# A recommender kernel: the dense part takes its tiles in another order, its second layer inside the first's last tile, its last layer as a row, and one weight load moves from POOL to SyncE

## The chip, the cores and the metric

One Trainium2 chip, one of its cores. The time is device microseconds of one execution. TensorE is PE (PEld is its weight load), VectorE is DVE, ScalarE is ACT, GpSimd is POOL and SyncE is SP. SP, ACT and POOL can each issue DMA transfers; waits are on semaphores. The kernel before takes 1141.02 us, the median of 3 runs (1139.97 to 1141.79).

## The reference, cut to what matters

B is 512 users, L 200 history items, E 64. The attention over the history takes nearly all of the time; what is changed lies behind it.

```python
base = concat([user_g (6*64), item_g (8*64), ctx_g (4*64), u_num, i_num, c_num,   # 3*64
               hist_att, author_pool, tag_pool, target_video * hist_att,
               target_video - hist_att], axis=-1)                                 # 512 x 1664
xl = base
for k in range(3):
    xw = (xl * cross_w[k]).sum(-1, keepdims=True)
    xl = base * xw + cross_b[k] + xl
h = relu(base @ D1 + d1)        # 1664 -> 512
h = relu(h @ D2 + d2)           # 512 -> 256
deep = h @ D3 + d3              # 256 -> 256
out = (concat([xl, deep], -1) @ Wh + bh)[..., 0]
```

## The kernel before, in words

All engines run programs written out by hand, in order; only semaphores tie them together. There are two parts.

**The main loop.** 16 blocks of 16 user pairs. For each block POOL issues 50 indirect DMAs (`gather`, L415), each of which fetches 128 embedding rows into `emb`; PE transposes these (L524), runs the attention network (L536, L573, L582) and counts author and tag ids (L548); `pool_product` (L558) then makes the pooled embeddings. It reads `parts[0]` (the author table) in products 0 to 3 and `parts[1]` (the tag table) in products 4 to 7. `pl_ok` counts the products. The last one, which `pl_ok` 8 reports, comes after block 15. SP moves the scores of each block (`move_scores`, L377).

**The dense part.** `base`, 512 x 1664, is built in the memory of `parts[0]`, in 13 tiles of 128 features (`KT`). Tiles 0 to 8 are the 18 categorical embeddings, which POOL gathers after its last block: 68 indirect DMAs, four for each feature, in order of the features, so two features fill a tile and `cats_got[k]` reports it. Feature 6 is there already (`tv`). Tile 9 (`KNUM`) holds the numeric features, tile 10 (`KATT`) the attention result, tile 11 (`KPOOL`) the pooled embeddings, tile 12 (`KMIX`) the products with the target. PE takes tiles in the order of the tuple `ORDER`. For each: `base_tile` transposes four 128x128 pieces (L695), ACT copies the result into `baseT` (L965), and `deep1` multiplies it with a tile of D1 (L706: four products of 128x512 in f32, which the trace shows as eight). `base_tile(n)` stands ahead of `deep1(n-1)`, so the copy is hidden. In positions 3 to 6 the last block's attention weights are spread between them (`spread`, L598; two in a position). After all but the last tile come twelve narrow products of the cross layers (`cross`, L713), and then the last tile.

**D1 in two parts.** D1's first five tiles (`D1e`, tiles 0 to 4, `KE` is 5) lie behind `base` in the memory of `parts[0]` and are loaded by POOL (L445) ahead of its gathers. D1's other eight tiles (`D1l`, tiles 5 to 12) lie in the memory of `parts[1]`; SP loads them, D2, D3 and a broadcast of Wh (L390 to L393) when `pl_ok` is 8. All four transfers count on one semaphore, `ld_late`. PE asks for all four together, ahead of the tile that first needs D1l:

```python
for n in range(1, KT):
    if ORDER[n] >= KE:
        pe.wait_ge(ld_late, 64)
```

**The end.** Four outputs of `deep1` go through ACT (L970) into `g1`; D2's products (L757) are taken output by output, all four of `g1` for the first, then a small product for the cross sums (L762), then all four for the second; ACT (L973) makes `g2`; eight products with one column each (L768) give the last layer with users on partitions; DVE adds the cross part, PE transposes the 4 columns (L771), DVE copies (L1357), SP writes out (L395).

## Time and profile before

| | |
|---|---|
| time, median of 3 | 1141.02 us (1139.97 to 1141.79) |
| profiled execution | 1144.84 us, its span 1143.0 us |
| granted PE clock, mean | 0.971 |
| PE | 1048.8 us busy (92%) |
| POOL | 850.0 us busy (74%), 776 gathers of the main loop with a mean of 969 ns |
| ACT | 755.0 us (66%) |
| DVE | 622.0 us (54%) |
| dense part, from its first transpose to the last | 1061.79 to 1123.71 us |
| from there to the end | 1123.71 to 1143.0 us |

A POOL gather and the issue time behind it come to 1.25 us together, so POOL is occupied throughout although the page gives it 74%. The profiled execution's time is 1.8 us above its span.

### The profile page before, as it was taken

The page shows a single profiled execution, that of the slowest core. Times are in us where ns is not written, and L with a number is a line of the kernel's source. Part 1 is how long each engine was busy: PE and PEld are TensorE (multiplying, and loading weights), DVE is VectorE, ACT ScalarE, POOL GpSimd, SP SyncE. Part 2 cuts the span into 40 slices and gives each one's busy share as a digit, 9 for nine tenths or more (in the row PEclk, how much of TensorE's full clock was granted, in tenths as well). Part 3 has the DMA queues.
Part 4 walks back from the last instruction along what each step waited for, and adds up shares of the span by engine and source line. Part 5 has one row for each costly group of instructions (what it writes and reads, how often), then busy time and mean ns, then how long its engine had stood idle before and what let it go on. Part 6 is the DMA issues. An engine that isn't in the chain of part 4 may idle for free.

```text
span 1143.0 us, 24230 instructions
## 1 busy us (share of the span) xinstructions
PE 1048.8 (92%) x7362; PEld 706.1 (62%) x7362; DVE 622.0 (54%) x1756; ACT 755.0 (66%) x1812; POOL 850.0 (74%) x883
## 2 busy tenths in 40 slices
PE   2349999999999999999999999999999999999798
PEld 1236667666676667666766577656766676657443
DVE  6155664666556663766465545656365646555311
ACT  1468886788658884888577666767478758766111
POOL 7687777777777777777777777777777777777771
PEclk9879999999999999999999899999999999989899
DMA  9851111111111111111111111111111111115631
GB/s 169 82 138 24 27 29 29 44 29 46 29 46 26 45 29 45 29 44 29 28 29 28 29 30 28 29 29 28 31 28 28 29 29 29 28 27 73 133 26 8
DMA packets 52448, 47.57 MB, mean 42 GB/s; under 512 B 19233, under 2 KB 36866, under 8 KB 52178
## 3 DMA queue, kind: packets, MB, share of 16 engines
q0 software_dynamic: 28240, 29.94, 15.4%
q1 hardware_dynamic: 21562, 12.57, 4.3%
q10 hardware_dynamic: 2504, 3.33, 1.0%
q8 instruction: 69, 1.13, 0.4%
q14 instruction: 73, 0.60, 0.2%
HBM read 45.37 MB, written 3.23 MB: 43 GB/s over the span
## 4 chain that ended last, share of the span: by engine, by line
POOL 40%; PE 35%; issue 14%; DMA 6%; ACT 3%; ACTq 1%; DVE 1%; POOLq 0%; SPq 0%; DVEq 0%
POOL emb L415 37%; PE ps L573 12%; PE ps L536 6%; PE ps L548 6%; DMA embT<-in_L_rec_item_emb 5%; PE ps L706 3%; POOL parts L415 3%; PE ps L558 2%; PE ps L582 2%; PE ps L524 2%; PE ps L598 1%; ACT h L853 1%; ACT idT L834 1%; PE ps L757 1%; DMA Wn<-in_L_rec_bc 0%
## 5 line engine op out<-in xcount | busy, mean ns | idle before, releaser
L415 POOL DMA_INDIRECT emb<-spare,istage x776 | 751.7, 969 | 240.8 <-issue 234.8
L573 PE MATMUL ps<-h,A2s 128*128 128x400 f32 x1024 | 410.2, 524 | 7.5 <-ACT h L870 6.4
L853 ACT ACTIVATE h<-ps,qbias 128x200 f32<-128x200 f32 x1024 | 353.7, 433 | 77.6 <-PE ps L536 77.6
L1132 DVE TENSOR_TENSOR oh_lo<-ps,idT 100x1024 bf16<-100x1024 bf16 x256 | 176.4, 689 | 240.2 <-PE ps L548 231.6
L573 PEld LDWEIGHTS ps<-h,A2s 128*128 128x128 f32 x1024 | 180.1, 196 | 106.0 <-issue 23.3
L548 PEld LDWEIGHTS ps<-oh_hi,oh_lo 100*128 100x128 bf16 x2048 | 180.7, 130 | 92.7 <-issue 78.9
L548 PE MATMUL ps<-oh_hi,oh_lo 100*128 100x98 bf16 x2048 | 218.3, 286 | 16.3 <-ACT cnt L863 16.0
L536 PE MATMUL ps<-embT,wq 64*128 64x200 f32 x2048 | 215.9, 349 | 10.3 <-issue 9.3
L870 ACT ACTIVATE h<-ps,vecT 128x400 f32<-128x400 f32 x256 | 153.8, 601 | 85.6 <-PE ps L573 85.5
L536 PEld LDWEIGHTS ps<-embT,wq 64*128 64x128 f32 x2048 | 174.5, 191 | 47.7 <-issue 29.8
L863 ACT ACTIVATE cnt<-ps 128x392 bf16<-128x392 f32 x256 | 129.3, 505 | 59.9 <-PE ps L548 51.7
L1132 DVE TENSOR_TENSOR oh_hi<-ps,idT 100x784 bf16<-100x784 bf16 x256 | 141.9, 554 | 0.0
L1123 DVE SCALAR_TENSOR_TENSOR wq<-A1p,qT,ps 128x256 f32<-128x256 f32 x256 | 115.0, 476 | 49.3 <-PE ps L536 44.1
L1186 DVE CUSTOM_DVE_ANT_0 junk<-ps,embT 128x200 bf16<-128x200 f32 x256 | 83.0, 362 | 77.0 <-PE ps L598 77.0
L524 PE MATMUL ps<-ident,emb 128*128 128x128 f32 x400 | 71.5, 291 | 21.4 <-DMA emb<-in_L_rec_item_emb,istage 11.2
L524 PEld LDWEIGHTS ps<-ident,emb 128*128 128x128 f32 x400 | 46.6, 149 | 66.8 <-issue 42.3
L845 ACT ACTIVATE embT<-ps 128x512 f32<-128x512 f32 (+1 forms) x112 | 61.5, 549 | 13.0 <-PE ps L524 13.0
L558 PEld LDWEIGHTS ps<-parts,cnt 128*128 128x128 bf16 x784 | 64.9, 98 | 4.9 <-issue 4.1
L558 PE MATMUL ps<-parts,cnt 128*128 128x192 bf16 x784 | 66.0, 246 | 1.1 <-ACT cnt L863 1.1
L881 ACT ACTIVATE srow<-ps,a3c 128x400 f32<-128x400 f32 x64 | 38.0, 595 | 32.5 <-PE ps L582 32.5
L582 PE MATMUL ps<-h,A3s 128*32 128x400 f32 x512 | 56.8, 516 | 0.5
L706 PE MATMUL ps<-cnt,parts 128*128 128x512 f32 x104 | 48.9, 617 | 1.2 <-ACT cnt L965 1.2
(167 smaller groups left out, 501.5 us busy)
## 6 DMA issues: line engine op xcount, KB each, us to landing
emb<-spare,istage POOLq DMA_INDIRECT x776, 2.4
spare<-in_L_rec_item_emb ACTq DMA_DIRECT2D x8, 384.0 KB, 11.8
embT<-in_L_rec_item_emb SPq DMA_DIRECT2D x6, 448.0 KB, 22.1
cnt<-in_L_rec_item_emb SPq DMA_DIRECT2D x6, 448.0 KB
Sc<-srow SPq DMA_DIRECT2D x128, 3.1 KB
parts<-in_L_rec_D SPq DMA_DIRECT2D x1, 2048.0 KB, 11.9
parts<-in_L_rec_D POOLq DMA_DIRECT2D x1, 1280.0 KB, 6.7
parts<-in_L_rec_A SPq DMA_DIRECT2D x2, 256.0 KB, 6.7
```

The source lines that it names most:

```text
L415: pool.indirect_dma_start(out=dst, out_offset=None, in_=table, in_offset=bass.IndirectOffsetOnAxis(ap=idx, axis=0)).then_inc(done, 16)
L524: i = nc.tensor.transpose(ps[:, BTR, P * n:P * n + P], emb[:, c, :], ident[:, :])
L536: i = mm(ps[:, BZ1 + 2 * (j % 2) + h, L * m:L * m + L], wq[E * h:E * h + E, j % 2, P * m:P * m + P], embT[E * h:E * h + E, u, L * j:L * j ...
L548: i = mm(ps[:, BCN, v:VS * NHI:VS], oh_lo[0:LH, j % 2, 2 * v + h, :], oh_hi[0:LH, j % 2, 2 * v + h, :], start=(h == 0), stop=(h == 1))
L558: i = mm(ps[:, bank, 0:3 * E], cnt[:, hi, :], parts[t][:, hi, :], start=(hi == 0), stop=(hi == NHI - 1))
L573: i = mm(z2, A2s[:, c, :], h1[:, j % 2, c, :], start=(c == 0), stop=(c == HK - 1))
L706: i = mm(ps[:, m, :], w[:, P * m:P * m + P], baseT[:, kf, :], start=(n == 0), stop=(n == KT - 1))
L853: i = nc.scalar.activation(h1[:, j % 2, m, L * h:L * h + L], ps[:, BZ1 + 2 * (j % 2) + h, L * m:L * m + L], ACT.Relu, bias=bias)
L863: nc.scalar.activation(cnt[:, :, v0:v0 + VS], ps[:, BCN, 0:VS * NHI].rearrange("p (h v) -> p h v", v=VS), ACT.Copy).then_inc(cn_mv, 1)
L870: nc.scalar.activation(h2[:, j % 4, :], ps[:, BZ2, 0:2 * L], ACT.Relu, bias=vecT[:, R_A2:R_A2 + 1]).then_inc(h2_ok, 1)
L1123: v.scalar_tensor_tensor(out=wq[:, j % 2, :], in0=A1p[:, :], scalar=q, in1=kA1, op0=ALU.mult, op1=ALU.add).then_inc(wq_ok, 1)
L1132: i = v.tensor_tensor(oh[0:LH, j % 2, :, :].rearrange("l v (m d) -> l v m d", d=2), kiota[0:LH, comp, 0:n].rearrange("l (m d) -> l m d", d ...
```

## The change

**The order of the tiles.** `ORDER` goes from 0, 1, 2, 3, 4, 9, 11, 5, 10, 6, 12, 7, 8 to 0, 9, 1, 11, 2, 3, 4, 5, 10, 6, 12, 7, 8. From the eighth on nothing differs. The rule for `ld_late` quoted above is not touched.

On PE, where the dense part begins, before (`parts` is `base`, `cnt` is `baseT`; L695 transposes a tile, L706 is the first layer):

```order
L695 MATMUL ps<-ident,parts 128x128 [waits cats_got0,ld_d1e,srow_ok]
L695 MATMUL ps<-ident,parts 128x128 x3
L695 MATMUL ps<-ident,parts 128x128 [waits cats_got1]
L695 MATMUL ps<-ident,parts 128x128 x3
L706 MATMUL ps<-cnt,parts 128x512 [waits ach,bT_mv]
L706 MATMUL ps<-cnt,parts 128x512 x3
L695 MATMUL ps<-ident,parts 128x128 [waits cats_got2,bT_mv]
L695 MATMUL ps<-ident,parts 128x128 x3
L706 MATMUL ps<-cnt,parts 128x512 [waits bT_mv]
L706 MATMUL ps<-cnt,parts 128x512 x3
```

and now (L702 and L717 are the same two lines of the changed kernel):

```order
L702 MATMUL ps<-ident,parts 128x128 [waits cats_got0,ld_d1e,srow_ok]
L702 MATMUL ps<-ident,parts 128x128 x3
L702 MATMUL ps<-ident,parts 128x128 [waits ach,ld_late]
L702 MATMUL ps<-ident,parts 128x128 x3
L717 MATMUL ps<-cnt,parts 128x512 [waits ach,bT_mv]
L717 MATMUL ps<-cnt,parts 128x512 x3
L702 MATMUL ps<-ident,parts 128x128 [waits cats_got1,bT_mv]
L702 MATMUL ps<-ident,parts 128x128 x3
L717 MATMUL ps<-cnt,parts 128x512 [waits bT_mv]
L717 MATMUL ps<-cnt,parts 128x512 x3
```

The tile in second place is tile 9, which is the first to stand behind the wait on `ld_late`; that wait was at the sixth place before (ahead of the transposes of tile 9 as well). The first layer's product with tile 0 now stands behind it.

**The tail.** The last tile's transposes go to two banks, and ACT and DVE copy one half each. The first layer's fourth output, the cross product and the second layer are interleaved: `deep2(kf)` takes both outputs for one `g1`. The last layer has one column as its weights and 256 users moving, so that the result is a row of 512; the cross part `fin[:, 4]` is added to it by four products with `ident`. ACT and DVE copy a half of the row each, and SP writes one row. The transpose at the end and the DVE addition go.

On PE, from the first layer's products with the last tile on, before (`emb` is `g1`, `h` is `xrow` or `g2`):

```order
L706 MATMUL ps<-cnt,parts 128x512 [waits bT_mv]
L706 MATMUL ps<-cnt,parts 128x512 x3
L713 MATMUL ps<-cnt 32x512
L757 MATMUL ps<-emb,parts 128x512 [waits ach] x4
L762 MATMUL ps<-xsum,h 128x4 [waits x_mv]
L762 MATMUL ps<-xsum,h 128x4 x3
L757 MATMUL ps<-emb,parts 128x512 x4
L768 MATMUL ps<-v,h 128x1 [waits ach,v3_ok]
L768 MATMUL ps<-v,h 128x1 x7
L771 MATMUL ps<-ident,fin 4x128 [waits fin_ok]
```

and now (L766 is the second layer, L788 the last, L793 the cross part):

```order
L717 MATMUL ps<-cnt,parts 128x512 [waits bT_half,bT_mv]
L717 MATMUL ps<-cnt,parts 128x512 x2
L724 MATMUL ps<-cnt 32x512
L766 MATMUL ps<-emb,parts 128x512 [waits ach]
L766 MATMUL ps<-emb,parts 128x512
L717 MATMUL ps<-cnt,parts 128x512 [waits bT_half,bT_mv]
L766 MATMUL ps<-emb,parts 128x512 [waits ach]
L766 MATMUL ps<-emb,parts 128x512
L777 MATMUL ps<-xsum,h 128x4 [waits x_mv]
L777 MATMUL ps<-xsum,h 128x4 x3
L766 MATMUL ps<-emb,parts 128x512 [waits ach]
L766 MATMUL ps<-emb,parts 128x512
```

Before, the second layer began when all of the first was done and copied; now a quarter of it (`deep2(0)`) stands ahead of the first layer's fourth output. After the rows shown come four products (L788) and four small ones (L793) in place of eight with one column and a transpose.

**The load of D1e.** SP issues it (L391 of the changed kernel) after the scores of block 8, where `pl_ok` is 4 already, and POOL no longer does.

```diff
@@ -302,7 +306,7 @@
 
 
         KNUM, KATT, KPOOL, KMIX = F_NUM // P, F_ATT // P, F_POOL // P, F_MUL // P
-        ORDER = (0, 1, 2, 3, 4, KNUM, KPOOL, 5, KATT, 6, KMIX, 7, 8)
+        ORDER = (0, KNUM, 1, KPOOL, 2, 3, 4, 5, KATT, 6, KMIX, 7, 8)
         assert sorted(ORDER) == list(range(KT)) and NCAT == 18
         POS = {kf: i for i, kf in enumerate(ORDER)}
 
@@ -382,7 +386,10 @@
             with sp.Fori(0, NT) as i:
                 load_tag(i)
                 move_scores(i + 2, False)
-            with sp.Fori(NT + 2, NBLK) as b:
+            move_scores(2 * Q, False)
+            sp.wait_ge(pl_ok, Q)
+            sp.dma_start(D1e, D1[0:P * KE, :].rearrange("(k p) n -> p k n", p=P)).then_inc(ld_d1e, 16)
+            with sp.Fori(2 * Q + 1, NBLK) as b:
                 move_scores(b, False)
 
 
@@ -391,8 +398,8 @@
             sp.dma_start(D2s, D2.rearrange("(k p) n -> p k n", p=P)).then_inc(ld_late, 16)
             sp.dma_start(D3s, D3.rearrange("(k p) n -> p k n", p=P)).then_inc(ld_late, 16)
             sp.dma_start(wh2, Wh[FEAT:, :].rearrange("(a n) o -> a (n o)", a=1).to_broadcast([P, H3])).then_inc(ld_late, 16)
-            sp.wait_ge(finT_ok, 1)
-            sp.dma_start(out.rearrange("(q p) -> q p", p=P), finT).then_inc(out_ok, 16)
+            sp.wait_ge(frow_ok, 2)
+            sp.dma_start(out.rearrange("(a n) -> a n", a=1), frow).then_inc(out_ok, 16)
             sp.wait_ge(out_ok, 16)
 
 
@@ -442,7 +449,6 @@
 
             pool.wait_ge(pl_ok, Q)
             pool.wait_ge(cat_ok, 1)
-            pool.dma_start(D1e, D1[0:P * KE, :].rearrange("(k p) n -> p k n", p=P)).then_inc(ld_d1e, 16)
             for f in range(NCAT):
                 if f == NU:
                     continue
@@ -692,17 +698,22 @@
                 if kf < NCAT // 2:
                     pe.wait_ge(cats_got[kf], 16 * Q * (2 - (kf == NU // 2)))
                 for q in range(Q):
-                    i = nc.tensor.transpose(ps[:, DEEP[n % 2], P * q:P * q + P],
+                    half = n == KT - 1 and q >= Q // 2
+                    i = nc.tensor.transpose(ps[:, BTR if half else DEEP[n % 2], P * q:P * q + P],
                                             base[:, q, P * kf:P * kf + P], ident[:, :])
-                i.then_inc(bT, 1)
-
-            def deep1(kf):
+                    if n == KT - 1 and q == Q // 2 - 1:
+                        i.then_inc(bT, 1)
+                i.then_inc(bT_last if n == KT - 1 else bT, 1)
+
+            def deep1(kf, ms=range(M1)):
                 n = POS[kf]
                 pe.wait_ge(bT_mv, n + 1)
                 if n == 0:
                     pe.wait_ge(ach, 2)
+                if n == KT - 1:
+                    pe.wait_ge(bT_half, 1)
                 w = D1e[:, kf, :] if kf < KE else D1l[:, kf - KE, :]
-                for m in range(M1):
+                for m in ms:
                     i = mm(ps[:, m, :], w[:, P * m:P * m + P], baseT[:, kf, :], start=(n == 0), stop=(n == KT - 1))
                     if n == KT - 1:
                         i.then_inc(pe_e, 1)
@@ -748,27 +759,40 @@
             for kf in ORDER[:-1]:
                 cross(kf)
             base_tile(ORDER[-1])
-            deep1(ORDER[-1])
+
+            def deep2(kf):
+                pe.wait_ge(ach, 2 + kf + 1)
+                for m in range(M2):
+                    i = mm(ps[:, DEEP[m], :], D2s[:, kf, P * m:P * m + P], g1[:, kf, :], start=(kf == 0), stop=(kf == M1 - 1))
+                    if kf == M1 - 1:
+                        i.then_inc(pe_e, 1)
+
+            deep1(ORDER[-1], range(M1 - 1))
             cross(ORDER[-1]).then_inc(x_ok, 1)
-            for m in range(M2):
-                for kf in range(M1):
-                    if m == 0:
-                        pe.wait_ge(ach, 2 + kf + 1)
-                    i = mm(ps[:, DEEP[m], :], D2s[:, kf, P * m:P * m + P], g1[:, kf, :], start=(kf == 0), stop=(kf == M1 - 1))
-                i.then_inc(pe_e, 1)
-                if m == 0:
-                    pe.wait_ge(x_mv, 1)
-                    for q in range(Q):
-                        i = mm(ps[:, BWB, 4 * q:4 * q + 4], xrow[:, P * q:P * q + P], xsum[:, :], start=True, stop=True)
-                    i.then_inc(xs_ok, 1)
+            deep2(0)
+            deep1(ORDER[-1], range(M1 - 1, M1))
+            deep2(1)
+            pe.wait_ge(x_mv, 1)
+            for q in range(Q):
+                i = mm(ps[:, BWB, 4 * q:4 * q + 4], xrow[:, P * q:P * q + P], xsum[:, :], start=True, stop=True)
+            i.then_inc(xs_ok, 1)
+            deep2(2)
+            deep2(3)
             pe.wait_ge(v3_ok, M2)
+            pe.wait_ge(ach, 2 + M1 + 1)
+
+            def head(kf, start, stop):
+                for r, bank in enumerate((BTR, BWB)):
+                    if kf == 0 and r == 1:
+                        pe.wait_ge(fin_ok, 1)
+                    i = mm(ps[0:1, bank, 0:HALF], v3[:, kf:kf + 1], g2[:, kf, HALF * r:HALF * r + HALF], start=start, stop=stop)
+                return i
+
+            head(0, True, False)
+            for q in range(Q):
+                mm(ps[0:1, (BTR, BWB)[q // 2], P * (q % 2):P * (q % 2) + P], fin[:, 4, q:q + 1], ident[:, :], start=False, stop=False)
             pe.wait_ge(ach, 2 + M1 + M2)
-            for q in range(Q):
-                for kf in range(M2):
-                    i = mm(ps[:, BTR, q:q + 1], g2[:, kf, P * q:P * q + P], v3[:, kf:kf + 1], start=(kf == 0), stop=(kf == M2 - 1))
-            i.then_inc(pe_e, 1)
-            pe.wait_ge(fin_ok, 1)
-            nc.tensor.transpose(ps[0:Q, BWB, 0:P], fin[:, 11, :], ident[:, :]).then_inc(pe_e, 1)
+            head(1, False, True).then_inc(pe_e, 1)
 
 
         @block.scalar
@@ -962,7 +986,8 @@
                                      ACT.Relu).then_inc(ach, 1)
             for n, kf in enumerate(ORDER):
                 act.wait_ge(bT, n + 1)
-                nc.scalar.activation(baseT[:, kf, :], ps[:, DEEP[n % 2], :], ACT.Copy).then_inc(bT_mv, 1)
+                w = B if n < KT - 1 else HALF
+                nc.scalar.activation(baseT[:, kf, 0:w], ps[:, DEEP[n % 2], 0:w], ACT.Copy).then_inc(bT_mv, 1)
                 if n == 0:
                     exps(NBLK - 1)
             for m in range(M1):
@@ -971,6 +996,8 @@
             for m in range(M2):
                 act.wait_ge(pe_e, 4 + M1 + m + 1)
                 nc.scalar.activation(g2[:, m, :], ps[:, DEEP[m], :], ACT.Relu, bias=vecT[:, R_D2 + m:R_D2 + m + 1]).then_inc(ach, 1)
+            act.wait_ge(pe_e, 4 + M1 + M2 + 1)
+            nc.scalar.activation(frow[:, HALF:B], ps[0:1, BWB, 0:HALF], ACT.Copy).then_inc(frow_ok, 1)
 
 
         @block.vector
@@ -1337,6 +1364,8 @@
             for kf in range(M2):
                 v.tensor_tensor_reduce(out=D3s[:, kf, :], in0=D3s[:, kf, :], in1=wh2, scale=1.0, scalar=0.0, op0=ALU.mult,
                                        op1=ALU.add, accum_out=v3[:, kf:kf + 1]).then_inc(v3_ok, 1)
+            dve.wait_ge(bT_last, 1)
+            v.tensor_copy(baseT[:, ORDER[-1], HALF:B], ps[:, BTR, HALF:B]).then_inc(bT_half, 1)
             dve.wait_ge(x_ok, 1)
             v.tensor_copy(xrow, ps[:, BWB, :]).then_inc(x_mv, 1)
             dve.wait_ge(xs_ok, 1)
@@ -1350,11 +1379,9 @@
                 link(v.tensor_scalar(f(t), f(t), kk[:, i:i + 1], None, ALU.add))
                 link(v.tensor_tensor(f(nxt), f(t), f(c), ALU.add))
             link(v.tensor_tensor(f(10), f(9), f(3), ALU.mult))
-            link(v.tensor_scalar(f(4), f(10), kk[:, 2:3], bhc[:, 0:1], ALU.add, ALU.add))
+            v.tensor_scalar(f(4), f(10), kk[:, 2:3], bhc[:, 0:1], ALU.add, ALU.add).then_inc(fin_ok, 1)
             dve.wait_ge(pe_e, 5 + M1 + M2)
-            v.tensor_tensor(f(11), ps[:, BTR, 0:Q], f(4), ALU.add).then_inc(fin_ok, 1)
-            dve.wait_ge(pe_e, 6 + M1 + M2)
-            v.tensor_copy(finT, ps[0:Q, BWB, 0:P]).then_inc(finT_ok, 1)
+            v.tensor_copy(frow[:, 0:HALF], ps[0:1, BTR, 0:HALF]).then_inc(frow_ok, 1)
 
 
 _INS = ["r_user_cat", "r_user_num", "r_ctx_cat", "r_ctx_num", "r_hist_ids", "r_hist_author_ids", "r_hist_tag_ids",
```

## Rows read from the trace of the kernel before

**Rows 1.** Part 4 of the page: the chain that ended last, by engine.

```profile
POOL 40%; PE 35%; issue 14%; DMA 6%; ACT 3%; ACTq 1%; DVE 1%; POOLq 0%; SPq 0%; DVEq 0%
```

**Rows 2.** Timeline of PE, 1060 to 1143: start, us, engine, line, operation, count, [idle before].

```profile
1061.79 1.07 PE L695 MATMUL ps<-ident,parts 128*128 128x128 f32 x8
1063.11 3.70 PE L706 MATMUL ps<-cnt,parts 128*128 128x512 f32 x8 [0.25 <-ACT cnt L965]
1072.68 1.09 PE L695 MATMUL ps<-ident,parts 128*128 128x128 f32 x4 [5.87 <-DMA parts<-in_L_rec_user_emb,cat_x]
1073.56 5.53 PE L706 MATMUL ps<-cnt,parts 128*128 128x512 f32 x8
1078.93 0.60 PE L695 MATMUL ps<-ident,parts 128*128 128x128 f32 x4
...
1097.37 0.60 PE L695 MATMUL ps<-ident,parts 128*128 128x128 f32 x4
...
1101.25 0.38 PE L719 MATMUL ps<-ident,attT 128*128 128x128 f32 x2
...
1123.71 0.66 PE L695 MATMUL ps<-ident,parts 128*128 128x128 f32 x4
```

**Rows 3.** Timeline of SP, 1061 to 1073: the issues of D1l and of Wh.

```profile
1062.07 0.41 SPq L390 DMA_DIRECT2D parts<-in_L_rec_D  x1
...
1063.69 2.54 SPq L393 DMA_DIRECT2D parts<-in_L_rec_Wh  x1
```

**Rows 4.** DMA issues, 1058 to 1070: issuer, count, KB each, us from issue to landing.

```profile
parts<-in_L_rec_D SPq DMA_DIRECT2D x1, 2048.0 KB, 11.9
...
parts<-in_L_rec_Wh SPq DMA_DIRECT2D x1, 128.0 KB, 15.9
...
parts<-in_L_rec_item_emb,cat_x POOLq DMA_INDIRECT x4, 8.1
```

**Rows 5.** Windows: us, busy PE, PEld, DVE, ACT, POOL, granted clock, DMA share, GB/s.

```profile
1068.00:1070.00 2.00, 0.00 (x0) 0.00 (x0) 1.21 (x5) 0.00 (x0) 1.42 (x2) 1.00 1.14 185
1070.00:1072.00 2.00, 0.00 (x0) 0.00 (x0) 0.00 (x0) 0.00 (x0) 1.45 (x2) 0.65 0.85 147
1072.00:1074.00 2.00, 1.32 (x5) 1.25 (x6) 0.00 (x0) 0.20 (x1) 1.63 (x2) 0.50 1.12 378
...
1076.00:1078.00 2.00, 2.00 (x4) 0.86 (x3) 0.00 (x0) 0.00 (x0) 1.70 (x2) 0.64 0.79 122
```

**Rows 6.** Timeline from 1118 on, all engines: the tail.

```profile
1124.40 0.60 ACT L965 ACTIVATE cnt<-ps 128x512 f32<-128x512 f32 x1 [9.57 <-PE ps L695]
...
1125.05 3.70 PE L706 MATMUL ps<-cnt,parts 128*128 128x512 f32 x8 [0.69 <-ACT cnt L965]
...
1129.66 3.70 PE L757 MATMUL ps<-emb,parts 128*128 128x512 f32 x8
...
1137.72 0.69 ACT L973 ACTIVATE h<-ps,vecT 128x512 f32<-128x512 f32 x1 [3.64 <-PE ps L757]
...
1138.56 1.92 PE L768 MATMUL ps<-v,h 128*128 128x1 f32 x16 [0.87 <-ACT h L973]
...
1140.80 0.27 PE L771 MATMUL ps<-ident,fin 128*4 128x128 f32 x1 [0.32 <-DVE fin L1355]
...
1141.41 0.30 SPq L395 DMA_DIRECT2D out<-wts  x1
```

**Rows 7.** The chain in order of time: POOL's issue of D1e, and a late gather.

```profile
1034.48 0.92 POOL parts L445
1035.71 0.99 POOL parts L415
...
1079.58 3.81 DMA parts<-in_L_rec_item_emb,cat_x
```

**Rows 8.** Part 6 of the page: DMA issues.

```profile
emb<-spare,istage POOLq DMA_INDIRECT x776, 2.4
...
parts<-in_L_rec_D POOLq DMA_DIRECT2D x1, 1280.0 KB, 6.7
```

**Rows 9.** Waits of PE over the span: us in total, times, longest.

```profile
PE ps L524 <- DMA emb<-spare,istage: 10.2, 8, 2.2
```

**Rows 10.** Timeline of SP, 600 to 640: the scores of block 8.

```profile
608.40 14.61 SPq L377 DMA_DIRECT2D Sc<-srow  x4
```

**Rows 11.** Timeline of PE, 612 to 640: group 3 of block 9.

```profile
637.56 0.48 PE L524 MATMUL ps<-ident,emb 128*128 128x128 f32 x1 [2.12 <-DMA emb<-spare,istage]
```

More of the change, by code:

```diff
@@ L64, in recommender @@
     assert 2 * E == P and PB * L == CH * P and NBLK % 2 == 0 and VS * PB * NBLK == 2 * B
+    assert M1 == 4 and M2 == 2
     assert HK == 2 and MID == P and FEAT == KT * P and H3 == H2
@@ L190, in recommender @@
         xrow = h2[:, :, :].rearrange("p a b -> p (a b)")[:, 0:B]
-        finT = pen[0:Q, 0:P]
+        frow = h2[:, :, :].rearrange("p a b -> p (a b)")[0:1, B:2 * B]
         tvq = tv[:, :, :].rearrange("p (a b) e -> p b a e", a=2)
@@ L272, in recommender @@
         fin_ok = sem("fin_ok")
-        finT_ok = sem("finT_ok")
+        frow_ok = sem("frow_ok")
+        bT_half = sem("bT_half")
+        bT_last = sem("bT_last")
         bT = sem("bT")
@@ L291, in recommender @@
         NT = NSL - 1
+        assert NT + 2 == 2 * Q
         half1 = lambda n: max(2 * n, 1)
```

## The prediction, made before the changed kernel ran

> **What bounds the kernel now.** I read the chain of waits first, then PE's timeline from 1060 us on, then the transfers of the same stretch. By engine, the chain has POOL ahead of PE, and both far ahead of all else [rows 1]: up to the last gathers POOL's issues set the pace. In the dense part the chain passes from a late gather to PE [rows 7], and PE then runs nearly without a gap to the end. PE's timeline [rows 2] shows one large hole: it transposes tiles 0 and 1 at 1061.79, multiplies tile 0 at 1063.11, then sits idle for 5.87 us until the gathers of tile 2 are there at 1072.68. Those gathers were late because they shared the DMA engines with the loads that SP issued from 1062.07 on [rows 3]: gathers issued in that stretch took up to 8.1 us [rows 4], against a median of 2.4 in the main loop [rows 8]. The hole cost the clock too: granted 0.50 at 1072 to 1074 and 0.64 at 1076 to 1078 [rows 5]. So the stretch around 1062 to 1080 has three things in it: a wait for data, a slow clock, and a large load that nobody waited for. Nobody did, because the first tile that asks for it came sixth, after 1083.
>
> **The step that decides: tile 9 in second place.** Tile 9's weights lie in D1l, so the unchanged rule puts the wait on all four late loads ahead of tile 9's transposes, and these stand ahead of the product with tile 0 (the first PE rows of the change show it). D1l is issued at 1062.07 and takes 11.9 us; the last of the four, Wh, is issued at 1063.69 and takes 15.9 [rows 3, 4]. So PE is let go at 1063.69 + 15.9 = 1079.6. The issue itself waits for the last pooled product, which reads the memory that D1l is written into; the change does not move it. PE therefore transposes tile 0 at 1061.79 and stands idle from 1062.2 to 1079.6, some 17.4 us, where before it had a hole of 5.87.
>
> From there I count PE's work with the durations of [rows 2]:
> - Positions 2 and 3 (tile 9 with the product of tile 0, tile 1 with the product of tile 9) have no attention products between. One such position is 1101.25 - 1097.37 = 3.88 us; two are 7.8.
> - Positions 4 to 7 carry the eight attention products, two in each, as positions 4 to 7 did before, with other tiles: 1097.37 - 1078.93 = 18.4 us.
> - From position 8 (tile 5) to the transposes of tile 8 the sequence is the same as before: 1123.71 - 1097.37 = 26.3 us.
> - The clock. Before, PE started again at 1072.68 and the clock was back at about 1077.4 (the window 1076 to 1078 has 0.64, so 28% of it at full clock) [rows 5], 4.7 us at 1.2 GHz, of which half is lost: 2.4 us. The two PE rows agree: 5.53 against 3.70 and 1.09 against 0.60 [rows 2]. After the longer hole I take the same 2.4.
>
> Sum: 1079.6 + 0.1 for the semaphore + 7.8 + 18.4 + 26.3 + 2.4 = 1134.6 for the transposes of the last tile, against 1123.71: 10.9 us later.
>
> Does a gather hold PE up on this way? Gathers come four to a feature at one in 1.25 us. The last one of tile 4 starts at 1079.58 and lands 3.81 later [rows 7]; tiles 5 to 8 follow 10 us apart, so tile 8 is there at about 1123.4. PE reaches tile 4 at about 1104 and tile 8 at 1134.6. None holds it. That also makes the 1.2 us (0.92 and the issue time to 1035.71 [rows 7]) that POOL saves without the issue of D1e worth nothing: all gathers are earlier, and nobody waits for them. The 5.87 us wait and its slow clock go, but they lie inside the new hole.
>
> **The load of D1e on SP.** The scores of block 8 are issued by 608.40 + 14.61 = 623.0 us [rows 10], and the load of 1280 KB, 6.7 us [rows 8], follows there. Queued behind it on SP are only the mask and scores of block 9, due from 635 on. But it falls upon the gathers of block 9, where PE has no lead: at 637.56 it already waits 2.12 us for one [rows 11]. Lower end: nothing. Upper end: a gather is late by 8.1 - 2.4 = 5.7 us [rows 4, 8], 2.1 of which fill the wait that is there, which leaves 3.6. PE has seven more such waits, longest 2.2 us, 10.2 in all with this one [rows 9], and since POOL's pace sets when these end, a delay of 3.6 is swallowed by the 8.1 us that are left. POOL itself isn't held. I take 0. The Trainium skill says in "DMA: Bandwidth & Descriptors", "Issuing engines are not separate DMA queues", that transfers issued by SP and by POOL run on the same engines and that moving one saves only issue time: by that rule too the move has no bandwidth to give, and its saving is POOL's 1.2 us.
>
> **The tail.** Before, it takes 1143.0 - 1123.71 = 19.3 us.
> - Half copies: ACT's 128x512 copy takes 0.60 and PE waits 0.69 for it [rows 6]. Two halves side by side, DVE's started 0.2 later, bring about 0.2 us.
> - Interleaving: the second layer starts at 1129.66, 4.61 after the first layer's row; eight first-layer instructions of 0.43 and two of the cross product are 4.3, so 0.3 goes. All of the products remain. I take 0.4 with the smaller waits around them.
> - The last layer: from the start of ACT's second `g2` at 1137.72 to SP's issue at 1141.41 are 3.7 us [rows 6]. Now the first output of the second layer is done one product, 0.86 us, ahead of the second; the two products with it (four instructions of 256 columns, half of 0.43 each, 0.86) and the four small ones (eight instructions, at most the 0.12 of one of the 16 in the last layer, 0.9 in all) run beside ACT's two copies. After ACT's second one (0.69, start 0.2 behind PE) PE is busy with these some 0.9 longer, then two more products take 0.86, then a copy of half a row (0.4, start 0.2) and SP. That is 0.2 + 0.69 + 0.9 + 0.86 + 0.6 = 3.3 us behind the second layer where there were 0.2 + 3.7 = 3.9. So 0.6 goes.
> Together 1.2 us; ends: 0, if the half rows on a single partition or the accumulation into two banks cost more than I count, and 2.2, if the small products hide wholly.
>
> **Sum.** 10.9 - 1.2 = 9.7 us more. The profiled execution would go from 1144.84 to 1154.5, its span from 1143.0 to 1152.7. It is 3.8 us above the median of the runs, 1141.02; by that median the forecast is 1150.7.
>
> **The rivals.**
> - A, not slower: the four loads come in early enough. They decide at one point: the new order has 28.6 us of work (7.8 + 18.4 + 2.4) up to tile 5, which came at 1097.37, and the tail gives 1.2 back, so with loads complete before 1070.0 it isn't slower. That is 7.9 us after the first issue for 2.9 MB, 370 GB/s. For it: the window 1072 to 1074 moved 378. Against it: 1068 to 1070 had 185 and 1070 to 1072 had 147 [rows 5], and nothing takes the gathers away from there. If the loads never held PE at all, the gathers would: tile 7 lands at 1083.4 + 30 - 1.2 = 1112.2, and its transposes (0.44), two first-layer products (eight instructions of 0.43 each, 6.9) and the cross products (24 instructions of a quarter of that, 2.6) put tile 8 at 1122.2, 1.5 earlier than now, and with the tail 2.7 us faster: 1138.3. Chance 3%.
> - B, the load in block 9 isn't swallowed: the 3.6 us arrive at the end, 1154.3. For it: PE's missing lead there. Against it: seven later waits. Chance 7%.
> - C, the clock stays down longer after 17 us of rest: another 4.7 us at half speed, 2.4 more, 1153.1. The row shows a hole of 5.87 us only. Chance 12%. Beside it: in "TensorE: Matmul & The Clock Gate" ("What's actually happening") the Trainium skill has the slow state as the default, released by activity; by that the length of the rest doesn't matter and C falls.
> - D, the late loads land 2 to 3 us sooner or later than in this one execution, since gathers and loads interleave otherwise when POOL is 1.2 us ahead: 1148 or 1153.5. Chance 12%.
> - The forecast as summed, within 1.5 us: 66%.
>
> **Numbers.** 0.2%, 2.3 us, is what a measurement of this kernel can tell. Only A ends below or within it: faster 2%, same 1%, slower 97%. Range: the sum with D on both sides and C above, 1147.5 to 1154.
>
> **What would show it.** In the profile after: tile 9's transposes idle some 17 us with the DMA of Wh as releaser; tile 0's product at about 1080 and at half clock until some 4.7 us later; no wait for a gather in the dense part; tile 8's transposes at about 1134.6; some 18.1 us from there to the end; the main loop's end unchanged near 1061. It is wrong if PE multiplies tile 0 at 1063, if the dense part's waits are for gathers, or if PE reaches 1061.79 more than 1 us late.

## The result

The changed kernel takes 1153.3 us, the median of 4 runs (1151.3 to 1156.8), against 1141.1 (1140.0 to 1141.8): 1.0102 of before, 95% interval 1.0068 to 1.0137. Measured once more, ten runs beside 28 of before, it is 1154.9 against 1145.7, 1.0076 (1.0047 to 1.0105). The ratios and their intervals are worked out from the single runs, not from the two medians, and leave out two of the runs of before told of further down, in which the chip was in a slower state. The forecast, 9.7 us more, is 1.0085 and lies in both intervals. The changed kernel is slower, by about 1%: both intervals lie above 1. The profiled execution has a span of 1153.0 us where that of before has 1143.0.

By engine, the chain of waits of the changed kernel (part 4 of its page), which answers to [rows 1]:

```profile
PE 67%; POOL 15%; DMA 7%; issue 6%; ACT 3%; ACTq 1%; DVE 1%; SPq 1%; POOLq 0%
```

The chain in order of time of the changed kernel, at the place where the dense part begins:

```profile
1063.61 0.87 SPq L399
1064.52 14.74 DMA parts<-in_L_rec_Wh
1079.31 1.12 PE ps L702 x4
```

The transfer that nobody waited for stands on the chain with 14.7 us. PE's timeline of the changed kernel shows the hole, where [rows 2] has 5.87 us:

```profile
1062.25 0.64 PE L702 MATMUL ps<-ident,parts 128*128 128x128 f32 x4
1079.31 1.12 PE L702 MATMUL ps<-ident,parts 128*128 128x128 f32 x4 [16.43 <-DMA parts<-in_L_rec_Wh]
1080.22 5.67 PE L717 MATMUL ps<-cnt,parts 128*128 128x512 f32 x8
...
1089.59 0.60 PE L702 MATMUL ps<-ident,parts 128*128 128x128 f32 x4
...
1108.04 0.60 PE L702 MATMUL ps<-ident,parts 128*128 128x128 f32 x4
...
1134.37 0.66 PE L702 MATMUL ps<-ident,parts 128*128 128x128 f32 x4
```

From 1079.31 on, no row of the dense part waits for a gather. The slow clock answers to [rows 5]; windows of the changed kernel (us, busy PE, PEld, DVE, ACT, POOL, granted clock, DMA share, GB/s):

```profile
1062.00:1064.00 2.00, 0.88 (x7) 0.64 (x6) 0.16 (x1) 1.41 (x3) 1.69 (x2) 0.97 0.62 33
1064.00:1066.00 2.00, 0.00 (x0) 0.00 (x0) 1.45 (x5) 0.00 (x0) 1.39 (x3) 0.50 1.24 142
...
1082.00:1084.00 2.00, 2.00 (x4) 0.94 (x3) 0.00 (x0) 0.00 (x0) 1.68 (x2) 0.50 0.15 31
1084.00:1086.00 2.00, 2.00 (x7) 0.80 (x6) 0.00 (x0) 0.00 (x0) 1.39 (x3) 0.91 0.10 18
```

PE is at 1.2 GHz from about 1063.9 to 1084.4, while [rows 5] have it there from about 1070.6 to 1077.4.

The tail of the changed kernel, all engines, which answers to [rows 6]:

```profile
1134.85 0.38 ACT L990 ACTIVATE cnt<-ps 128x256 f32<-128x256 f32 x1 [9.35 <-PE ps L702]
1135.07 0.42 DVE L1368 COPY cnt<-ps 128x256 f32<-128x256 f32 x1 [20.51 <-PE ps L702]
1135.64 2.81 PE L717 MATMUL ps<-cnt,parts 128*128 128x512 f32 x6 [0.61 <-DVE cnt L1368]
...
1148.28 0.69 ACT L998 ACTIVATE h<-ps,vecT 128x512 f32<-128x512 f32 x1 [0.17 <-PE ps L766]
...
1149.11 1.04 PE L793 MATMUL ps<-ident,fin 128*1 128x128 f32 x8
...
1149.99 1.03 PE L788 MATMUL ps<-h,v 128*1 128x256 f32 x4
...
1151.49 0.27 SPq L402 DMA_DIRECT2D out<-h  x1
```

From the last tile's transposes to SP's issue it is 1151.49 - 1134.37 = 17.12 us, against 1141.41 - 1123.71 = 17.70.

### The profile page after: what moved, and what is told of

Same layout as the page of the kernel before. It is cut to its first block, busy times and chain, and to the rows that moved or that the text cites. A ratio compares the mean times of both kernels' runs of the same rounds, so it can differ in the third digit from the quotient of the medians.

```text
span 1153.0 us, 24220 instructions
## 1 busy us (share of the span) xinstructions
PE 1047.1 (91%) x7361; PEld 704.5 (61%) x7361; DVE 623.0 (54%) x1756; ACT 753.6 (65%) x1813; POOL 845.9 (73%) x882
## 4 chain that ended last, share of the span: by engine, by line
PE 67%; POOL 15%; DMA 7%; issue 6%; ACT 3%; ACTq 1%; DVE 1%; SPq 1%; POOLq 0%
PE ps L579 23%; POOL emb L422 15%; PE ps L542 12%; PE ps L554 11%; PE ps L564 5%; DMA embT<-in_L_rec_item_emb 5%; PE ps L717 4%; PE ps L588 4%; PE ps L530 3%; PE ps L604 2%; DMA parts<-in_L_rec_Wh 1%; ACT h L877 1%; ACT idT L858 1%; PE ps L766 1%; DMA Wn<-in_L_rec_bc 0%
## 5 line engine op out<-in xcount | busy, mean ns | idle before, releaser
L554 PEld LDWEIGHTS ps<-oh_hi,oh_lo 100*128 100x128 bf16 x2048 | 180.2, 130 | 93.5 <-issue 79.8
L530 PE MATMUL ps<-ident,emb 128*128 128x128 f32 x400 | 71.4, 291 | 17.8 <-DMA emb<-spare,istage 11.5
L717 PE MATMUL ps<-cnt,parts 128*128 128x512 f32 x104 | 49.1, 617 | 0.9 <-DVE cnt L1368 0.6
## 6 DMA issues: line engine op xcount, KB each, us to landing
parts<-in_L_rec_D SPq DMA_DIRECT2D x1, 2048.0 KB, 11.9
```

The costliest lines, as they stand in the source:

```text
L530: i = nc.tensor.transpose(ps[:, BTR, P * n:P * n + P], emb[:, c, :], ident[:, :])
L554: i = mm(ps[:, BCN, v:VS * NHI:VS], oh_lo[0:LH, j % 2, 2 * v + h, :], oh_hi[0:LH, j % 2, 2 * v + h, :], start=(h == 0), stop=(h == 1))
```

## The experiments

**What a run's time can tell here.** The runs of one kernel spread over 2 to 16 us, and the next two views show one source of it. POOL at the start of the kernel before:

```profile
46.51 0.95 POOL L415 DMA_INDIRECT emb<-spare,istage  x1 [4.50 <-DMA spare<-in_L_rec_item_emb]
```

and of the experiment `e2_order_only` below, whose profiled span was 1157.8 us:

```profile
56.02 0.94 POOL L415 DMA_INDIRECT emb<-spare,istage  x1 [13.12 <-DMA spare<-in_L_rec_item_emb]
```

At that point POOL waits for a copy of the embedding table, which no edit here touches. In 13 of the 14 profiled executions the trace shows that wait, with 2.9 to 13.1 us, and part of its length is still there at the dense part: in `e2_order_only` it was 8.6 us longer than before, POOL's last gather of the main loop came 4.1 us later and PE's first transposes 4.2. It isn't the only source, as `e6_no_interleave` below had 1.5 us more of it and its first transposes 4.4 later. Over all 14, PE's first transposes of the dense part came between 1058.3 and 1066.1 us. So beside the medians I compare the executions from those first transposes on.

**e2_order_only**: is it the order alone?

```diff
-        ORDER = (0, 1, 2, 3, 4, KNUM, KPOOL, 5, KATT, 6, KMIX, 7, 8)
+        ORDER = (0, KNUM, 1, KPOOL, 2, 3, 4, 5, KATT, 6, KMIX, 7, 8)
```

> The kernel before with the new order of the tiles alone; D1e on POOL and the old tail stay. Theory: the wait on Wh's transfer is there, 16 to 17 us, and the time is that of before plus 10.0 to 10.9 us, 1151 to 1152. Rival (part of the loss is from the load of D1e or the tail): under 1150.

Measured: 1155.9 us in the median against 1145.7, ratio 1.0081 (1.0052 to 1.0109), which is some 9.3 us. Its timeline of PE:

```profile
1065.98 0.64 PE L695 MATMUL ps<-ident,parts 128*128 128x128 f32 x4
1083.28 1.12 PE L695 MATMUL ps<-ident,parts 128*128 128x128 f32 x4 [16.67 <-DMA parts<-in_L_rec_Wh]
```

From the first transposes to the end: 1157.8 - 1065.98 = 91.8 us, against 90.8 and 89.8 in two executions of the whole change, and 81.2 before. One line of the change carries the whole loss. The 1.0 and 2.0 us more than with the whole change are the tail's missing gain (0.7), a hole 0.2 to 0.3 us longer and a first product (5.83 us) 0.2 and 1.1 slower.

**e1_old_order** and **e1_again**: the reverse, the whole change without that line.

> The changed kernel with the old order of the tiles; D1e on SP and the new tail stay. Theory (the wait on the four late loads ahead of tile 9 is the whole loss): it is gone, and what is left is the tail's gain, 0.7 us as the two profiles have it: 1140.4 us, tile 9's transposes without a wait on a load. Rival (the load of D1e in block 9, or something in the tail, adds to the loss, since the median rose by 12.2 us while the two profiled spans differ by 10.0): 1142 to 1144.

> The changed kernel with the old order, once more. Theory: about 1 to 2 us under before: 0.6 by the tail, up to 1.2 by POOL's saved issue where gathers are waited for.

Measured: 1144.7 against 1145.7, ratio 0.998 (0.9955 to 1.0005), and again 1141.4 against 1143.3, ratio 0.997 (0.9945 to 0.9994). The hole of 16 us is gone in both. The first expectation named a time of 1140.4; that was on the level of the first runs of before, and only the ratio can be held against it: 0.9994 was expected, and the rival's 1142 to 1144 would be 1.0008 or more, which lies outside both intervals. From the first transposes to the end it is 79.9 and 80.4 us. PE's timeline of the first execution:

```profile
1064.10 1.07 PE L702 MATMUL ps<-ident,parts 128*128 128x128 f32 x8
...
1069.92 0.63 PE L702 MATMUL ps<-ident,parts 128*128 128x128 f32 x4 [0.80 <-DMA parts<-in_L_rec_user_emb,cat_x]
...
1078.80 0.83 PE L702 MATMUL ps<-ident,parts 128*128 128x128 f32 x4 [4.81 <-DMA parts<-in_L_rec_item_emb,cat_x]
```

The wait for tile 2's gathers, 5.87 us before, was 0.80 in this execution and 5.10 in the second. It had not gone: here PE stood 4.81 us before tile 3 instead, 5.6 in all. PE came 29.0 us behind POOL's first dense gather here (1064.10 - 1035.13), in the second execution 27.1 (1061.92 - 1034.81), so how late PE is decides which tile it waits for.

**after_again**: where the changed kernel's spread comes from.

> The changed kernel once more, beside the others. Its four runs so far went from 1151.3 to 1156.8, those of before from 1140.0 to 1141.8. Theory (the end of the wait is the landing of the loads, which moves from run to run, as does the length of the slow clock behind it): 1152 to 1153 in the median, again with a spread of some 5 us, and in this profile the wait ends at another time or the clock comes back at another time than in the first (79.31 and 84.2 us past 1000). Rival: 1151 with a spread under 2 us; then the first four were not typical.

Measured: 1154.9 us (1149.9 to 1158.7), above the 1152 to 1153 expected, as before was 4.6 us above its first runs too. The spread is 8.8 us; before, in the same rounds, has 13.4 by the same count as the ratios (1141.3 to 1154.7). So the spread isn't the change's. Its profiled execution:

```profile
1058.89 0.64 PE L702 MATMUL ps<-ident,parts 128*128 128x128 f32 x4
1075.92 1.12 PE L702 MATMUL ps<-ident,parts 128*128 128x128 f32 x4 [16.40 <-DMA parts<-in_L_rec_Wh]
1076.83 4.70 PE L717 MATMUL ps<-cnt,parts 128*128 128x512 f32 x8
```

The hole is the same length, 16.40 and 16.43, as it should be if loads and PE both start from the last pooled product. What does move is the slow product behind it, 4.70 against 5.67. The theory was right on the clock and wrong on the landing.

**e4_fine_wait**: PE waits for D1l alone. The other three loads are awaited ahead of the last tile's product (not shown).

```diff
-            sp.dma_start(D1l, ...).then_inc(ld_late, 16)
+            sp.dma_start(D1l, ...).then_inc(ld_d1l, 16)
...
-                    pe.wait_ge(ld_late, 64)
+                    pe.wait_ge(ld_d1l, 16)
```

> The changed kernel, but D1l counts on a semaphore of its own and PE waits for it alone ahead of tile 9; D2, D3 and Wh are awaited ahead of the last tile. Theory (PE is let go when the awaited transfer lands, so 11.9 us after the first issue in place of 14.7 us after the last): the wait is about 4.9 us shorter, and the dense part from its first transposes to the end takes 85.9 us in place of 90.8 and 89.8. Rival (D1l is slowed as much by the others as by its own size, or the gathers of tiles 1 to 3 take the place of the wait): 89 us or more.

Measured: ratio 1.004 (1.0016 to 1.0064), 1149.2 against 1143.2. Its timeline of PE:

```profile
1076.05 1.11 PE L703 MATMUL ps<-ident,parts 128*128 128x128 f32 x4 [13.03 <-DMA parts<-in_L_rec_D]
1076.96 6.11 PE L718 MATMUL ps<-cnt,parts 128*128 128x512 f32 x8
```

The releaser is now D1's transfer. The hole is 3.4 us shorter, not 4.9: D1l took 13.3 us in this execution where [rows 4] has 11.9. And the slow clock took 0.4 more. The dense part is 1150.2 - 1062.39 = 87.8 us, 2 to 3 less than with the common wait; 85.9 was expected. Of a loss of 8.6 to 9.6 us in that stretch, the grouping of four transfers on one semaphore is thus about a quarter to a third (by the ratios, 1.004 against 1.0076, it could be up to a half), D1l's own landing the rest.

**e9_filled_hole**: what does the hole cost beyond its length?

```diff
+                if n == 1:
+                    for _ in range(18):
+                        mm(ps[:, DEEP[1], :], A2s[:, 0, :], embT[:, 1, 0:512], start=True, stop=True)
                 if ORDER[n] >= KE:
                     pe.wait_ge(ld_late, 64)
```

> The changed kernel with 18 products of 128x512 in f32 whose results nobody uses, put between tile 0's transposes and the wait on the late loads; they take 15.5 us at full clock, a little less than the hole. Theory (the hole costs 2 to 2.6 us beyond itself, by the clock): tile 9's transposes 0.60 and tile 0's product 3.6 us in place of 1.12 and 5.67 or 4.70, the granted clock at 1.00 from there on, and the dense part from tile 0's transposes to the end 88.0 us in place of 90.8 and 89.8, the wait's end unmoved. Rival (the product was slow for something other than the clock, the gathers landing in the memory it reads from): the same 5 to 5.7 us.

Its timeline of PE (one execution):

```profile
1058.33 0.64 PE L702 MATMUL ps<-ident,parts 128*128 128x128 f32 x4
1058.80 15.62 PE L740 MATMUL ps<-embT,A2s 128*128 128x512 f32 x36
1076.72 0.66 PE L702 MATMUL ps<-ident,parts 128*128 128x128 f32 x4 [2.31 <-DMA parts<-in_L_rec_Wh]
1077.21 3.60 PE L717 MATMUL ps<-cnt,parts 128*128 128x512 f32 x8
```

and its windows:

```profile
1072.00:1076.00 4.00, 2.42 (x6) 0.76 (x4) 0.00 (x0) 0.00 (x0) 2.86 (x4) 1.00 0.71 125
1076.00:1078.00 2.00, 1.28 (x6) 0.88 (x7) 0.00 (x0) 0.58 (x1) 1.69 (x2) 1.00 0.59 41
```

The clock stays up and both operations are at full speed. From the end of the wait to the end of the kernel it is 1148.0 - 1076.72 = 71.3 us; without the filling 73.7, 72.8 and, with the finer wait, 74.2. So the clock costs 1.5 to 2.9 us, by one filled execution, and the rival falls: the gathers landed here too. The wait's end did move, against both: 18.4 us behind the first transposes where it was 17.1, as SP's issues of D2 and D3 took 1.32 and 1.09 us and Wh's came 3.2 us behind the first transposes in place of 2.3 and 1.9. Whether PE's reads had part in that, this one execution can't tell. The whole dense part, 89.7 us, is therefore hardly shorter, and 88.0 was missed.

**e3_own_weights**: the order kept, the weights placed to suit it. `EARLY` is the sorted first five tiles of `ORDER`, `LATE` the other eight; `runs` gives their contiguous stretches.

```diff
-            sp.dma_start(D1e, D1[0:P * KE, :]...).then_inc(ld_d1e, 16)
+            for i, k, c in runs(EARLY):
+                sp.dma_start(D1e[:, i:i + c, :], D1[P * k:P * (k + c), :]...).then_inc(ld_d1e, 16)
...
-                w = D1e[:, kf, :] if kf < KE else D1l[:, kf - KE, :]
+                w = D1e[:, EARLY.index(kf), :] if kf in EARLY else D1l[:, LATE.index(kf), :]
...
-                if ORDER[n] >= KE:
+                if ORDER[n] in LATE:
```

> The changed kernel, new order, but D1e holds the weights of the first five tiles in the new order (0, 9, 1, 11, 2) and D1l those of the other eight, each loaded in three transfers; so the first tile that asks for the late loads stands sixth again. Theory: PE reaches that wait at 1079.5 to 1080, when the loads are just in; from then on gathers bound it, tile 8 comes at 1122.2 and the time is 1138.5. Rival (the order itself is no good: with the tiles that need no gather taken early, PE runs into the gathers of tiles 5 to 8 with waits of 4, 1 and 2 us and its clock falls): 1140 to 1142.

Measured: 1144.6 against 1145.7, ratio 0.9988 (0.9968 to 1.0008). Its timeline of PE:

```profile
1061.32 0.63 PE L716 MATMUL ps<-ident,parts 128*128 128x128 f32 x4
1062.11 0.66 PE L716 MATMUL ps<-ident,parts 128*128 128x128 f32 x4 [0.15 <-ACT parts L998]
1062.64 5.40 PE L731 MATMUL ps<-cnt,parts 128*128 128x512 f32 x8
...
1080.72 0.60 PE L716 MATMUL ps<-ident,parts 128*128 128x128 f32 x4
...
1102.30 0.63 PE L716 MATMUL ps<-ident,parts 128*128 128x128 f32 x4 [3.60 <-DMA parts<-in_L_rec_item_emb,cat_x]
...
1112.28 0.63 PE L716 MATMUL ps<-ident,parts 128*128 128x128 f32 x4 [2.04 <-DMA parts<-in_L_rec_ctx_emb,cat_x]
...
1122.42 0.66 PE L716 MATMUL ps<-ident,parts 128*128 128x128 f32 x4
```

PE reaches tile 3, the first that asks for the late loads, at 1080.72, and there is no wait. From there the gathers bind, as both theory and rival had it: PE stands 0.20 us before tile 5, 3.60 before tile 6 and 2.04 before tile 7. The two differed in the time, and the interval holds them both (1138.5 would be 0.9977, the rival's 1140 to 1142 0.9991 to 1.0008). The dense part is 79.8 us, 1.4 under before. That includes the tail and D1e's move. The old order with these two has 79.9, 80.4 and 79.8 (e1_old_order, e1_again and e6_no_interleave), so by this measure the order itself gives 0 to 0.6 us: it saves the wait for tile 2 or 3 and meets the gathers of later tiles.

One row stands out: the product with tile 0 took 5.40 us in place of 3.70, at 1.2 GHz from 1062.8 to 1066.2, though PE had no hole there. It did so in e8_cross_in_hole below too, and not in e8_again, whose product took 3.70; the two dense parts are 79.6 and 79.5 us, as the later waits for gathers take the loss up. So a slow product there need not come from a hole, and of the price that e9 gives the hole, some may be paid without it.

**e8_cross_in_hole** and **e8_again**: e3 with work put into the hole before tile 6.

```diff
                 elif n < KT - 1:
+                    if n == 9:
+                        pe.wait_ge(att_ok, HALF)
+                        for kf in ORDER[:8]:
+                            cross(kf)
                     base_tile(ORDER[n])
...
-            for kf in ORDER[:-1]:
+            for kf in ORDER[8:-1]:
                 cross(kf)
```

> The kernel with the weights of the first five tiles in D1e, with eight of the twelve early cross products taken ahead of tile 6's transposes, where PE waits 3.6 us for gathers. Theory (that hole is free and the cross products behind tile 7 are on the path): tile 8's transposes come 1.0 us earlier against the last gather's issue and then wait for its landing; from POOL's first dense gather to the end 106 us in place of 107.1. Rival (tile 8's gathers were what released it): the same 107.1.

> The kernel with own weights for the first five tiles and eight cross products in the hole, once more, beside the two that follow. Theory: 2 to 3 us under before (0.998), and 1 us under both others, since both orders end at the last gathers and this one has the cross products out of the way. Rival: no difference that 5 rounds can tell, since the main loop's start moves every run by several us.

Measured: ratio 0.9979 (0.9958 to 0.9999), again 0.9969 (0.9949 to 0.9989), 1141.4 against 1143.3. The timeline of PE in the first execution:

```profile
1101.06 0.63 PE L716 MATMUL ps<-ident,parts 128*128 128x128 f32 x4 [1.52 <-DMA parts<-in_L_rec_item_emb,cat_x]
...
1121.25 0.63 PE L716 MATMUL ps<-ident,parts 128*128 128x128 f32 x4 [1.51 <-DMA parts<-in_L_rec_ctx_emb,cat_x]
```

The cross products fill over half of the hole: 1.52 us are left before tile 6, 2.26 before tile 7 (not shown), and tile 8 now waits for its gathers. From the last gather's issue to its transposes it is 4.1 us (1121.25 - 1117.16) in place of 4.6 (1122.42 - 1117.86): 0.5 us, where 1.0 was expected, since the landing itself was just behind. From POOL's first dense gather to the end it is 106.7 us, against 107.1; 106 was expected. The kernel before has 107.3, e1_again 107.5. By the ratios this version beats the kernel before by some 2 to 4 us, and the changed one by more. The second expectation, 1 us under both others, was not met by the times: e1_again, which keeps the old order, has 0.997 as well, as the rival had it.

**e5_tail_only** and **e5_again**: the tail alone, in the kernel before.

> The kernel before with the new tail alone: old order, D1e on POOL. Theory (the load of D1e on SP is worth POOL's 1.2 us for gathers that the old order does wait for, tiles 2 and 3; the tail 0.7): dense part from PE's first transposes about 80.5 us, with POOL's first dense gather 1.2 us later against the end of its last block than where SP loads D1e, and a wait for tile 2's gathers that is longer again, 3 to 6 us. Rival (the short wait of 0.8 us for tile 2 in the kernel with the old order and SP's load came from PE being late in that execution, not from the moved load): how long the wait is goes by how far PE is behind POOL, whoever loads D1e.

> The kernel before with the new tail alone. Theory: 0.6 us under before, ratio 0.9995, which five rounds don't tell from 1. Rival (the row at the end costs in the write-out what it saves on PE): over 1.0005.

Measured: 0.9992 (0.997 to 1.0015), which tells nothing, as expected. The first was profiled only, the second ran twelve times. The executions: tile 8's transposes at 1122.59, SP's issue at 1139.71, 17.12 us, the same as in the whole change and 0.58 under before. The dense part is 81.0 us in both, 80.5 was expected. The wait for tile 2 was 6.52 and 6.10 us. With the load of D1e on POOL PE's first transposes stand 26.1 to 26.4 us behind POOL's first dense gather in four executions; with the load on SP it is 27.1 to 27.3 in six, for which POOL's saved issue of 1.2 us accounts, and 29.0 to 30.2 in four.

Those four (the first of the changed kernel, e1_old_order, e4, e6) are the only ones in which the clock stood at half between 1010.3 us and the dense part, about or behind the last wait for a gather of the main loop: for 3.4 us in the two with 29.0, for 6.8 in the two with 30.0 and 30.2. In the changed kernel, PE's timeline and its windows (columns as above):

```profile
1012.12 0.33 PE L530 MATMUL ps<-ident,emb 128*128 128x128 f32 x1 [2.36 <-DMA emb<-spare,istage]
```

```profile
1010.00:1015.00 5.00, 2.88 (x12) 2.16 (x13) 2.04 (x6) 1.87 (x5) 3.78 (x5) 0.77 0.16 34
1015.00:1020.00 5.00, 4.99 (x31) 2.77 (x29) 2.10 (x7) 3.01 (x8) 3.78 (x5) 0.89 0.13 29
```

So in these PE's lateness goes with a slow clock in the last block, and is near the half of its length that such a clock costs. The load of D1e, nearly 400 us earlier, is not what delays it directly: at 1012.12 PE was waiting for a gather, so it was carrying no delay of its own. Why the clock fell there in these four and not in the others stays open.

**e6_no_interleave**: old order, D1e on SP, half copies and row, but the second layer output by output behind the whole first.

> The changed kernel with the old order of tiles and the second layer taken output by output behind the whole first layer, as before; half copies and the row stay. Theory (interleaving brought next to nothing, since PE has the same products and waits only 0.3 us in the old sequence): from the last tile's transposes to the end 18.6 to 18.8 us, the same as with it, 18.6. Rival (it brought the 0.4 us that the prediction counted): 19.0 us.

Timeline of PE and SP (one execution):

```profile
1127.26 0.66 PE L702 MATMUL ps<-ident,parts 128*128 128x128 f32 x4
1128.52 3.67 PE L717 MATMUL ps<-cnt,parts 128*128 128x512 f32 x8 [0.61 <-DVE cnt L1370]
1132.13 1.05 PE L724 MATMUL ps<-cnt 128*32 128x512 f32 x2
1133.10 3.70 PE L776 MATMUL ps<-emb,parts 128*128 128x512 f32 x8
...
1144.30 0.27 SPq L402 DMA_DIRECT2D out<-h  x1
```

17.04 us from transposes to SP's issue, 0.08 under the interleaved tail (18.64 to the end of the span, as the theory had it). In this one execution the interleaving brings nothing.

## Why the prediction was right, and where it missed

- **The wait on the four late loads.** Forecast: PE let go at 1079.6 by Wh. Measured: 1079.31, by Wh. e2 and e1 show that the order alone does it. That the two times are so close is partly luck: Wh was issued 0.8 us later (1064.52 against 1063.69) and landed 14.7 us after that, not 15.9. Counted from the first transposes, the wait ended after 17.1 us (17.3 in e2) where 17.8 were forecast. Rival D, a landing 2 to 3 us off, was not seen.
- **Positions 2 and 3 with the slow clock.** Forecast 7.8 + 2.4 = 10.2; measured 1089.59 - 1079.31 = 10.3. The clock came back 5.1 us after PE's restart, in after_again 3.1, in e4 6.0; e9 puts its price at 1.5 to 2.9. Rival C, a longer slow clock after the longer rest, was not borne out: behind holes of 13.0 to 16.7 us the clock came back 3.1 to 6.0 us after the restart, behind those of 3.3 to 6.5 us (e5, e6, e1 and before) 3.7 to 6.0. That the forecast took just 4.7 us of it is luck within that spread.
- **Positions 4 to 7, and 8 on.** Forecast 18.4 and 26.3; measured 18.45 and 26.33. Tile 8 at 1134.37 against 1134.6.
- **No gather holds PE.** As forecast; the waits of PE on gathers in the dense part are gone.
- **The load of D1e, taken as nothing.** It went out at 625.06 and took 6.4 us; the same group of block 9 stood at 636.71 without a wait, where [rows 11] has 2.12 us. Rival B falls: PE waited for gathers again later, last at 1012.12, so a delay from block 9 was swallowed. But the main loop's end, 1062.25 against 1061.79, is near the forecast by two things that nearly cancel: POOL's last gather of the main loop came 1.5 us earlier (1032.03 against 1033.54), and PE came 2.0 us later behind it, with the slow clock of the last block. POOL's 1.2 us were indeed of no use with the new order. With the old one they may be: e1's ratios, 0.998 and 0.997, lie below the tail's 0.9992, but the intervals overlap.
- **The tail: the step that missed.** Forecast 1.2 us, measured 0.66 (18.63 against 19.29). Its three terms: the half copies 0.07 (1.27 against 1.34 to the first layer) in place of 0.2, as DVE starts 0.22 after ACT and PE still waits 0.61 for it; the interleaving 0.03 (12.64 against 12.67 to the second `g2` copy) in place of 0.4; the last layer 0.48 (3.21 against 3.69) in place of 0.6; the 0.08 left over lie behind SP's issue. The interleaving was mis-sized because I took the 0.3 us between the first layer's products and the second's as a wait that order could remove. It isn't: behind the cross product the next row starts 0.98 us later in both kernels (1128.68 to 1129.66, and 1138.38 to 1139.36).
- **Rival A**, loads in before 1070: no. e3 shows what would have been had they not held PE: 1.4 us less in the dense part, and 1.9 in the span, not the 2.7 named. The gathers were forecast well (tile 8 at 1122.42 against 1122.2); the rest is mostly the tail, which gives 0.7 and not 1.2.

By the change's own parts, then: the order +10.2 us, the tail -0.7, the main loop's end 0.5 later (1062.25 against 1061.79), and together 10.0, against 9.7 forecast. From the first transposes to the last tile's it took 0.7 us less than forecast (72.1 against 72.8), the tail 0.5 more and the main loop 0.5 more, so the sum is closer than its terms. The medians of the first runs are 12.2 us apart, 2.6 above the forecast 1150.7; no term accounts for the 2.2 us beyond the profiles' 10.0, and with the spread of the runs, four of each kernel, none has to.

## What to carry to other kernels

Before a tile is taken earlier, look at every wait that stands ahead of it in the loop, those for weights too: a load that nobody waited for costs no wait of its own where it stands, and its whole landing time where it is asked for first. A rule such as `ORDER[n] >= KE` ties the order to a placement in memory; change one and the other has to follow (e3), and transfers that share one semaphore and are awaited together are all as late as the last. Filling a stall on an in-order engine moves the wait to the next resource: here the gathers, whose pace left 0 to 0.6 us of the 5.87 and the slow clock to be had by the order.

## What the runs showed of the hardware

- The clock of an idle PE fell 1.0 us after its last work in the changed kernel, 2.4 in after_again and 3.8 before, and came back 3.1 to 6.0 us after its restart. It doesn't take a hole: in e3 and e8_cross_in_hole it fell at 1062.8 and 1062.1 us, with PE idle for no more than 0.15 us just before, and in e9 it stayed up over 2.31 us of idleness. What the clock costs thus differs between executions: behind nearly the same hole the changed kernel took 73.7 and 72.8 us to its end.
- SP's issue of the broadcast of Wh, 2.54 us in [rows 3], took 3.53 in the changed kernel and 1.4 to 4.1 in the others; those of D2 and D3 took 0.5 to 1.3 us. So even the moment at which a transfer is issued isn't fixed by the program.
- The wait of 2.9 to 13.1 us for the copy near 46 us and a slow clock in the last block (PE 2 to 3 us later in four of 14 executions) both move the dense part's start, which came between 1058.3 and 1066.1 us: a change in a stage of 80 us is better read from that stage than from the whole time.
